# Two transformer layers on one core: 33-column local attention, with the score products moved to the head of the loop pass and the large products cut into four column groups

## The chip, the cores and the metric

The kernel runs on one NeuronCore of one Trainium2 chip, in one launch. The metric is the device time of that launch in microseconds (us). The program of before was timed three times: 3730.7, 3734.0 and 3735.7 us, so the median is 3734.0 us. A separate execution was taken with the hardware profiler; all durations below are from that one.

Five engines work side by side and wait for each other through semaphores: TensorE (PE: matrix products and transposes, out of SBUF into PSUM; its weight loads have a row of their own, PEld), VectorE (DVE), ScalarE (ACT), GpSimd (POOL) and the queue that issues DMAs (SP).

## The reference, cut to what matters

The input is 16 sequences of 256 tokens with 128 features, in float32. Two layers come one after another; each is an attention part and a feed-forward part, each added to a residual stream:

- layer 0: causal attention with 16 heads, then a mixture of low-rank experts whose gates come from each sequence's first token
- layer 1, attention part: retention with rotary positions, a gate and an output product
- layer 1, feed-forward part: itself a stack of six blocks of local attention and a gated MLP. The change lies here.

One of the six blocks computes, in the reference's words cut short:

```python
x = attn_layer(shift_tokens(x), Wqkv[i], ...) + x    # 16 heads of 64, q and k normalised, scaled rotary
#   sim[i, j] = 8 * q_i . k_j, for the 33 keys j = i-32 .. i; softmax; times v; times Wo
x = ffn_layer(shift_tokens(x), ln_g[i], ...) + x     # layernorm, W1 (128 -> 2 x 341), a * gelu(gate), W2 (341 -> 128)
```

`shift_tokens` takes the upper 64 features from the token before. A query sees its own key and the 32 before it, hence 33 columns of scores.

## The kernel before, in words

The whole stream stays in SBUF, features on the partitions. The function `layers` (from line 1087) runs the six blocks. For each engine it writes out a program of its own; the order of the instructions on an engine is the order of the Python code.

**The attention part** of a block goes through 16 sequences x 2 tiles of 128 tokens x 2 halves of 8 heads: 64 steps. The steps are software-pipelined: the call `iteration(j, ...)` does the first stage of step j, the second of step j-1 and so on up to five steps back; `live(lag)` says whether the step `lag` back exists, `n(lag)` its number, and `at(j, lag, size)` which of `size` buffers it uses. A loop (`Fori`, line 1143) goes through sequences 2 to 14 of a block; one pass of it holds the four steps of a sequence, so it has 13 passes in a block, and the steps ahead of it and behind it are written out. On PE one step issues, in this order:

- `project(1)` (line 1372): the 128 tokens' keys, one product of a 128x128 stationary operand (the tokens) with 512 moving columns (the weights)
- on every second step a transpose of a finished result (line 1474); `turn_probabilities` (line 1391): four 128x128 transposes
- `spin(1)` (line 1379): four transposes of the rotated keys; `project(0)`: the queries, as the keys; `spin(0)`: four transposes of the rotated queries
- `apply_probabilities` (line 1415): 14 or 16 products with a stationary operand of 32 columns and 128 moving columns
- `values` twice (line 1434): 16 products with a stationary operand of 32 columns and 256 moving columns
- `scores` of the step before (line 1453): 32 products, 64 rows deep, 32 stationary and up to 64 moving columns; it waits for the queries and keys that ACT has copied out of PSUM

A float32 product is recorded as two matmuls in the profile, each with its weight load; a transpose is one. Where the stationary operand has 32 columns, it occupies one of four column groups of the PE array, and products in different groups can be at work at once. A row of the profile shows the part of the array that is used: `128*128` is the full array, `128*32` a column group, `64*32` half of one in depth.

**The MLP part** takes the 4096 tokens in eight chunks of 512. On PE, `chunk` (from line 1484) turns the next chunk (four transposes, line 1332), makes six products `up` (line 1352; 114 stationary columns, 512 moving), three products `down` (line 1361; 114 deep, 128 stationary columns, 512 moving), and turns a chunk back (four transposes, line 1340). Six of a block's eight chunks lie in a loop of two chunks a pass (line 1158). In the last chunk stand the products that make the next block's weights (line 1294) and the next block's first two projections (`first_projections`, line 1304).

The other engines follow: ACT squares the projections, copies out of PSUM and takes exponents; DVE rotates, sums, subtracts maxima; POOL adds and scales. Who waits for whom is set by hand through semaphores counted per step (`passed(n(lag))`).

Of the kernel before, what the change touches and what calls it, by code (L numbers as in the profile page):

```python
# [45 lines left out]
INNER = WH * WD  # L46
HALF = 8
STEPS = TILES * (WH // HALF)
# [22 lines left out]
def passed(count):  # L71
    return count + 1


def keep_clock(nc, bank, weights, columns, count):
    for _ in range(count):
        nc.tensor.matmul(bank[:, 0:P], weights[:], columns[:], start=True, stop=True)


# [1000 lines left out]
def layers(nc, sem, sb, h, xT, spare0, spare1, banks, ident, centre_w, mean_w, wqk, wv, wo, wvo, base, scl, tab, keep, w1, w2, col,  # L1080
# [70 lines left out]
    def at(j, lag, size):  # L1151
        return (j - lag) % size
# [27 lines left out]
    with nc.Block() as block:  # L1180
# [105 lines left out]
        def _(pe):  # L1286
# [11 lines left out]
            def first_projections(layer):  # L1298
                pe.wait_ge(S["fused_taken0"], passed(layer * 2 + 2))
                pe.wait_ge(S["fused_taken1"], passed(layer * 2 + 2))  # L1300
                pe.wait_ge(S["shifted"], passed(layer * B * TILES * 2 + 2))
                pe.sem_inc(sem("gate"), 1)
                for i in (1, 0):
                    nc.tensor.matmul(banks[:, i, :], xs[0][:], wqk[:, i * INNER:i * INNER + C],
                                     start=True, stop=True).then_inc(S["qk"], 1)

            def one_layer(layer):
# [36 lines left out]
                def up(c, k, m, early=False):  # L1344
                    pair = UP[(k + m) % 2]
                    if m == 0:
                        pe.wait_ge(M["normed"], passed(done + c + 1))
                    if not early:
                        pe.wait_ge(M["made"], passed((done + c) * MG + m - 1))
                    pe.sem_inc(sem("gate"), 1)  # L1350
                    for vg in range(2):
                        last = nc.tensor.matmul(banks[0:MC, pair[vg], :], w1[:, 2 * m + vg, :], nm[k],  # L1352
                                                start=True, stop=True)
                    last.then_inc(M["up"], 1)

                def down(c, k, groups=range(MG)):
                    pe.wait_ge(M["residual"], finished(layer, c - 1))
                    for m in groups:
                        pe.wait_ge(M["made"], passed((done + c) * MG + m + 1))
                        pe.sem_inc(sem("gate"), 1)  # L1360
                        last = nc.tensor.matmul(banks[:, DOWN[k], :], w2[:, m, :], hid[k][m],  # L1361
                                                start=(m == 0), stop=(m == MG - 1))
                    if m == MG - 1:
                        last.then_inc(M["down"], 1)

                def iteration(j, seq, n, live, final):
# [4 lines left out]
                    def project(i):  # L1371
                        nc.tensor.matmul(banks[:, i, :], x[:], wqk[:, i * INNER + hh * C:i * INNER + (hh + 1) * C],  # L1372
                                         start=True, stop=True).then_inc(S["qk"], 1)

# [65 lines left out]
                    def scores():  # L1440
                        pe.wait_ge(S["q_ready"], passed(n(1)))
                        pe.wait_ge(S["k_ready"], passed(n(1)))
                        if live(2):
                            pe.wait_ge(S["centred"], passed(n(2)))
                        pe.sem_inc(sem("gate"), 1)
                        tk, hk = ((j - 1) % STEPS) // 2, (j - 1) % 2
                        queries = qT[at(j, 1, 2)]
                        for g in range(NPAIR):
# [13 lines left out]
                        last.then_inc(S["scored"], 1)  # L1462

                    if live(0):
                        if live(1):
# [41 lines left out]
                    if live(3):  # L1507
                        values(0)
                        values(1)
                    if live(1):  # L1510
                        scores()
                    if tail and j == 2:
# [564 lines left out]
```

## Time and profile before

| what | value |
|---|---|
| time, median of three runs | 3734.0 us |
| the profiled execution: its time / its span | 3731.1 us / 3729.1 us |
| PE busy | 3592.4 us, 96% of the span |
| DVE / POOL / ACT busy | 3003.0 us (81%) / 2592.7 us (70%) / 2450.6 us (66%) |
| granted clock of TensorE, mean | 0.995 of full speed |
| where the six blocks lie | from 554 us on |

Busy time is the time in which at least one instruction of the engine is open. On PE the ends are modelled, and one matmul begins while the one before is still open; so what a piece of work costs on PE is read here from the start of one group to the start of the next (the timeline), not from busy time. The profiled execution was 2.9 us faster than the median of the runs.

### The profile page before, as it was taken

What the parts mean: (1) busy time and instruction counts of PE and PEld (TensorE: products, weight loads), DVE (VectorE), ACT (ScalarE), POOL (GpSimd) and SP (SyncE); (2) the same over time, 40 slices, a digit from 0 to 9 for tenths busy, and PEclk for the clock granted to TensorE, in tenths of its full rate; (3) what the DMA queues carried; (4) which work ended last, traced back from release to release, by engine and by line L of the source; (5) the groups of instructions that cost most, each with busy time, mean ns of one, the idle gap of its engine ahead of it and who ended that gap; (6) DMA issues with size and microseconds to landing.
All of it is one profiled execution on the core that took longest, in us unless ns stands there. A gap on an engine that the chain in (4) does not pass through costs nothing.

```text
span 3729.1 us, 155713 instructions
## 1 busy us (share of the span) xinstructions
PE 3592.4 (96%) x61911; PEld 2338.1 (63%) x61911; DVE 3003.0 (81%) x5780; ACT 2450.6 (66%) x5476; POOL 2592.7 (70%) x2646
## 2 busy tenths in 40 slices
PE   8999999999999999999999999999999999999999
PEld 5666666666656666556666466666466665566664
DVE  6886668888778888678888588887788886788885
ACT  7885666777647777457777367776477774576763
POOL 4552338888648888468888288886488884688882
PEclk9999999999999999999999999999999999999999
DMA  2000000000000000000000000000000000000000
GB/s 80 0 0 1 0 0 2 0 6 0 2 24 1 0 6 0 25 2 0 6 0 1 24 2 0 6 0 2 24 1 0 6 0 25 2 0 6 0 1 23
DMA packets 11849, 26.00 MB, mean 7 GB/s; under 512 B 2396, under 2 KB 6664, under 8 KB 10896
## 3 DMA queue, kind: packets, MB, share of 16 engines
q1 hardware_dynamic: 11664, 23.36, 1.8%
q8 instruction: 137, 2.24, 0.2%
q14 instruction: 48, 0.39, 0.0%
HBM read 21.26 MB, written 2.10 MB: 6 GB/s over the span
## 4 chain that ended last, share of the span: by engine, by line
PE 80%; POOL 2%; issue 2%; ACT 1%; DVE 1%; POOLq 0%; ACTq 0%; DVEq 0%
PE banks L1372 19%; PE banks L1434 18%; PE banks L1415 9%; PE banks L1379 9%; PE banks L1453 8%; PE banks L1352 7%; PE banks L1391 4%; PE banks L1361 3%; POOL w_t L1239 1%; PE banks L1340 1%; PE banks L1474 1%; PE banks L1294 0%; POOL w_t L1246 0%; PE banks L1332 0%; DVE w_t L1571 0%
## 5 line engine op out<-in xcount | busy, mean ns | idle before, releaser
L1571 DVE TENSOR_TENSOR w_t<-banks,w_tab 128x512 f32<-128x512 f32 x1536 | 972.7, 675 | 108.4 <-ACT w_sq L1746 105.9
L1239 POOL TENSOR_TENSOR w_t<-w_t 128x512 f32<-128x512 f32 x768 | 983.0, 1280 | 101.6 <-DVE w_t L1571 101.6
L1372 PE MATMUL banks<-w_qk,w_xs 128*128 128x512 f32 x1512 | 806.9, 615 | 36.4 <-issue 31.6
L1434 PE MATMUL banks<-w_vo,w_xv 128*32 128x256 f32 x12288 | 820.9, 382 | 0.0
L1746 ACT ACTIVATE w_sq<-banks 128x512 f32<-128x512 f32 x768 | 459.1, 599 | 520.3 <-PE banks L1372 495.3
L1434 PEld LDWEIGHTS banks<-w_vo,w_xv 128*32 128x32 f32 x12288 | 450.0, 111 | 185.7 <-issue 7.7
L1379 PEld LDWEIGHTS banks<-ident,w_t 128*128 128x128 f32 x3072 | 368.3, 140 | 230.3 <-issue 226.2
L1575 DVE TENSOR_REDUCE w_ss<-w_sq 128x16 f32<-128x1024 f32 x384 | 468.3, 1220 | 36.7 <-ACT w_sq L1746 10.1
L1379 PE MATMUL banks<-ident,w_t 128*128 128x128 f32 x3072 | 461.7, 273 | 14.8 <-POOL w_t L1246 13.5
L1255 POOL TENSOR_TENSOR w_pr<-w_fold,w_keep 128x512 f32<-128x512 f32 x384 | 454.1, 1183 | 0.5
L1780 ACT ACTIVATE w_us<-banks 128x512 f32<-128x512 f32 x768 | 411.6, 585 | 46.0 <-PE banks L1434 46.0
L1269 POOL TENSOR_TENSOR w_fold<-w_fold,w_tot 128x264 f32<-128x264 f32 x384 | 241.7, 629 | 270.1 <-DVE w_tot L1666 270.1
L1415 PE MATMUL banks<-w_us,w_prT 128*32 128x128 f32 x11520 | 421.4, 279 | 4.7 <-ACT w_prT L1796 4.7
L1246 POOL TENSOR_TENSOR w_t<-w_t,w_rn 128x512 f32<-128x512 f32 x384 | 400.1, 1042 | 8.8 <-ACT w_rn L1753 8.8
L1453 PEld LDWEIGHTS banks<-w_kT,w_qT 64*32 64x32 f32 x24576 | 264.2, 105 | 172.1 <-issue 172.0
L1415 PEld LDWEIGHTS banks<-w_us,w_prT 128*32 128x32 f32 x11520 | 316.5, 110 | 70.4 <-issue 69.8
L1453 PE MATMUL banks<-w_kT,w_qT 64*32 64x64 f32 (+1 forms) x24576 | 326.3, 221 | 16.0 <-ACT w_qT L1822 15.8
L1263 POOL TENSOR_TENSOR w_fold<-w_fold,w_rn 128x264 f32<-128x264 f32 x384 | 242.7, 632 | 129.9 <-DVE w_fold L1653 115.6
L1391 PEld LDWEIGHTS banks<-ident,w_pr 128*128 128x128 f32 x1536 | 184.9, 141 | 152.2 <-issue 151.4
L1372 PEld LDWEIGHTS banks<-w_qk,w_xs 128*128 128x128 f32 x1512 | 227.0, 189 | 80.3 <-issue 59.4
L1772 ACT ACTIVATE logv<-banks,m_col 114x512 f32<-114x512 f32 x144 | 98.9, 687 | 256.5 <-PE banks L1352 256.5
L1352 PE MATMUL banks<-logv,m_w 128*114 128x512 f32 x576 | 266.7, 596 | 0.0
(218 smaller groups left out, 5608.5 us busy)
## 6 DMA issues: line engine op xcount, KB each, us to landing
w_qk<-w_qk_in SPq DMA_DIRECT2D x6, 1024.0 KB, 4.9
w_v<-w_v_in SPq DMA_DIRECT2D x6, 512.0 KB, 5.8
w_o<-w_o_in SPq DMA_DIRECT2D x6, 512.0 KB, 6.4
m_w<-m_w_in SPq DMA_DIRECT2D x6, 342.0 KB
xT<-x_in SPq DMA_DIRECT2D x4, 512.0 KB, 6.1
out<-kept SPq DMA_DIRECT2D x8, 256.0 KB, 2.0
m_w<-m_w_in SPq DMA_DIRECT2D x6, 171.0 KB
r_tab<-r_tab_in SPq DMA_DIRECT2D x1, 512.0 KB
```

The source lines that it names most:

```text
L1239: nc.gpsimd.tensor_tensor(half, half, t2[b][:, i * C:(i + 1) * C], ALU.add).then_inc(S[added], 1)
L1255: nc.gpsimd.tensor_tensor(pr[at(j, 3, 2)][:], seen, keep[:].unsqueeze(2).broadcast_to([P, 2, HALF, WIN]), ALU.mult)\
L1352: last = nc.tensor.matmul(banks[0:MC, pair[vg], :], w1[:, 2 * m + vg, :], nm[k], start=True, stop=True)
L1372: nc.tensor.matmul(banks[:, i, :], x[:], wqk[:, i * INNER + hh * C:i * INNER + (hh + 1) * C], start=True, stop=True).then_inc(S["qk"], 1)
L1379: last = nc.tensor.transpose(banks[:, 3 + i, g * P:(g + 1) * P], source[:, lo:lo + P], ident[:])
L1415: last = nc.tensor.matmul(banks[WIN * w:WIN * (w + 1), 7, 0:P], prT[:, 2 * par + s, WIN * w:WIN * (w + 1)], rhs, start=(hv == 0 and par + ...
L1434: last = nc.tensor.matmul(banks[WIN * g:WIN * (g + 1), UBANK[a], lo:lo + 2 * P], x[:, WIN * w:WIN * (w + 1)], wvo[:, first:first + 2, :].r ...
L1453: last = nc.tensor.matmul(score_slots(par)[WIN * w:WIN * (w + 1), g, 2 + skip:2 + 2 * WIN], queries[rows, g, WIN * w:WIN * (w + 1)], kT[ro ...
L1571: nc.vector.tensor_tensor(turned, source, table.unsqueeze(1).broadcast_to([P, HALF, 2, WD // 2]), ALU.mult).then_inc(S[name], 1)
L1575: nc.vector.tensor_reduce(ss[b][:], sq[:].rearrange("p a h d -> p (a h) d"), AX, ALU.add)\
L1746: nc.scalar.activation(sq[:, i].rearrange("p h d -> p (h d)"), banks[:, i, :], ACT.Square)\
L1780: nc.scalar.activation(us[at(j, 3, 4)][:, 2 * a:2 * a + 2].rearrange("p w a n -> p (w a n)"), banks[:, UBANK[a], :], ACT.Copy).then_inc(S[ ...
```

## The change

One new function, `by_columns`, and two edits in the PE program of `layers`; no other engine's instructions, semaphores or buffers are touched.

1. The call of `scores` moves from the end of `iteration` to its head, and everything in it shifts by one step: `n(1)` becomes `n(2)`, `at(j, 1, 2)` becomes `at(j, 2, 2)`. The products are the same, for the same step; they now stand behind the loop's branch and not ahead of it.
2. Every product with 512 moving columns in `layers` (projections, `first_projections`, `up`, `down`) goes through `by_columns`: the stationary operand is cut into groups of 32 columns (for `up` three of 32 and one of 18), the moving operand into two halves of 256 columns, so that one product becomes eight.

```diff
+def by_columns(nc, out, weights, moving, start=True, stop=True):
+    count, width = weights.shape[-1], moving.shape[-1]
+    for at in range(0, width, 256):
+        for lo in range(0, count, 32):
+            hi = min(lo + 32, count)
+            last = nc.tensor.matmul(out[lo:hi, at:at + 256], weights[:, lo:hi], moving[:, at:at + 256],
+                                    start=start and at == 0, stop=stop and at + 256 >= width)
+    return last
...
                     def project(i):
-                        nc.tensor.matmul(banks[:, i, :], x[:], wqk[:, i * INNER + hh * C:i * INNER + (hh + 1) * C],
-                                         start=True, stop=True).then_inc(S["qk"], 1)
+                        by_columns(nc, banks[:, i, :], x[:], wqk[:, i * INNER + hh * C:i * INNER + (hh + 1) * C]).then_inc(S["qk"], 1)
...
                     def scores():
-                        pe.wait_ge(S["q_ready"], passed(n(1)))
-                        pe.wait_ge(S["k_ready"], passed(n(1)))
-                        if live(2):
-                            pe.wait_ge(S["centred"], passed(n(2)))
+                        pe.wait_ge(S["q_ready"], passed(n(2)))
+                        pe.wait_ge(S["k_ready"], passed(n(2)))
+                        if live(3):
+                            pe.wait_ge(S["centred"], passed(n(3)))
                         pe.sem_inc(sem("gate"), 1)
-                        tk, hk = ((j - 1) % STEPS) // 2, (j - 1) % 2
-                        queries = qT[at(j, 1, 2)]
+                        tk, hk = ((j - 2) % STEPS) // 2, j % 2
+                        queries = qT[at(j, 2, 2)]
...
+                    if live(2):
+                        scores()
                     if live(0):
                         if live(1):
                             pe.wait_ge(S["k_rotated"], passed(n(1) * 2))
...
                     if live(3):
                         values(0)
                         values(1)
-                    if live(1):
-                        scores()
```

What PE's program holds around the end of a pass of the attention loop, before (w_vo and w_xv belong to `values`, w_kT and w_qT to `scores`, w_qk and w_xs to the projections; REGISTER_ALU and COMPARE_AND_BRANCH at L1143 are the loop's own, and what follows them is the first step behind the loop):

```order
L1372 MATMUL banks<-w_qk,w_xs 128x512
L1379 MATMUL banks<-ident,w_t 128x128 x4
L1415 MATMUL banks<-w_us,w_prT 32x128 x16
L1425 REGISTER_ALU
L1434 MATMUL banks<-w_vo,w_xv 32x256 x16
L1453 MATMUL banks<-w_kT,w_qT 32x64 x32
L1143 REGISTER_ALU
L1143 COMPARE_AND_BRANCH
L1372 MATMUL banks<-w_qk,w_xs 128x512
L1474 MATMUL banks<-ident,w_y 128x128
L1391 MATMUL banks<-ident,w_pr 128x128 x4
L1379 MATMUL banks<-ident,w_t 128x128 x4
```

The same place in the changed program, whose lines have other numbers (L85 is `by_columns`, L1440 `values`, L1459 `scores`):

```order
L85 MATMUL banks<-w_qk,w_xs 32x256 x8
L1385 MATMUL banks<-ident,w_t 128x128 x4
L1421 MATMUL banks<-w_us,w_prT 32x128 x16
L1431 REGISTER_ALU
L1440 MATMUL banks<-w_vo,w_xv 32x256 x16
L1153 REGISTER_ALU
L1153 COMPARE_AND_BRANCH
L1459 MATMUL banks<-w_kT,w_qT 32x64 x32
L85 MATMUL banks<-w_qk,w_xs 32x256 x8
L1482 MATMUL banks<-ident,w_y 128x128
L1397 MATMUL banks<-ident,w_pr 128x128 x4
L1385 MATMUL banks<-ident,w_t 128x128 x4
```

The sequence of the products is the same; the loop's branch has moved from behind `scores` to ahead of it. One projection of 512 columns has become eight products of 32 by 256, with transposes over the full array right ahead of it or right behind it.

In the MLP's loop, PE's program before, from the first `down` product of a chunk to the next chunk's transposes (logv with m_w is `up`, norm with m_w is `down`, ident with logv or norm are the transposes):

```order
L1361 MATMUL banks<-norm,m_w 128x512
L1349 REGISTER_ALU
L1352 MATMUL banks<-logv,m_w 114x512 x2
L1337 REGISTER_ALU
L1340 MATMUL banks<-ident,logv 128x128 x4
L1359 REGISTER_ALU
L1361 MATMUL banks<-norm,m_w 128x512
L1359 REGISTER_ALU
L1361 MATMUL banks<-norm,m_w 128x512
L1328 ISA
L1332 MATMUL banks<-ident,norm 128x128 x4
```

And after, from the last of the `up` products of that chunk on:

```order
L85 MATMUL banks<-logv,m_w 32x256 x3
L85 MATMUL banks<-logv,m_w 18x256
L1346 REGISTER_ALU
L1349 MATMUL banks<-ident,logv 128x128 x4
L1367 REGISTER_ALU
L85 MATMUL banks<-norm,m_w 32x256 x8
L1367 REGISTER_ALU
L85 MATMUL banks<-norm,m_w 32x256 x8
L1337 ISA
L1341 MATMUL banks<-ident,norm 128x128 x4
```

Nothing changes places; the transposes, which use the full array, now stand between products in column groups.

## Rows read from the trace of the kernel before

**Rows 1.** The page: busy time of each engine, granted clock, chain by line.
```profile
PE 3592.4 (96%) x61911; PEld 2338.1 (63%) x61911; DVE 3003.0 (81%) x5780; ACT 2450.6 (66%) x5476; POOL 2592.7 (70%) x2646
...
PEclk9999999999999999999999999999999999999999
...
PE banks L1372 19%; PE banks L1434 18%; PE banks L1415 9%; PE banks L1379 9%; PE banks L1453 8%; PE banks L1352 7%; PE banks L1391 4%; PE banks L1361 3%; POOL w_t L1239 1%; PE banks L1340 1%; PE banks L1474 1%; PE banks L1294 0%; POOL w_t L1246 0%; PE banks L1332 0%; DVE w_t L1571 0%
```

**Rows 2.** PE's waits: for whom; us in total, times, longest.
```profile
PE banks L1372 <- issue: 31.6, 74, 0.5
...
PE banks L1453 <- ACT w_qT L1822: 15.8, 12, 1.3
```

**Rows 3.** Timeline of PE, one attention step: start, us open, line, tiles, form, count.
```profile
2013.74 1.12 PE L1372 MATMUL banks<-w_qk,w_xs 128*128 128x512 f32 x2
2014.70 0.60 PE L1391 MATMUL banks<-ident,w_pr 128*128 128x128 f32 x4
2015.14 0.60 PE L1379 MATMUL banks<-ident,w_t 128*128 128x128 f32 x4
2015.58 1.02 PE L1372 MATMUL banks<-w_qk,w_xs 128*128 128x512 f32 x2
2016.44 0.60 PE L1379 MATMUL banks<-ident,w_t 128*128 128x128 f32 x4
2016.97 1.08 PE L1415 MATMUL banks<-w_us,w_prT 128*32 128x128 f32 x32
2017.87 1.91 PE L1434 MATMUL banks<-w_vo,w_xv 128*32 128x256 f32 x32
2019.70 0.86 PE L1453 MATMUL banks<-w_kT,w_qT 64*32 64x64 f32 x64
2020.60 1.10 PE L1372 MATMUL banks<-w_qk,w_xs 128*128 128x512 f32 x2
```

**Rows 4.** Timeline of PE in layer 0: column groups followed by transposes.
```profile
203.47 0.64 PE L457 MATMUL banks<-a_prT,a_v 128*32 128x256 f32 x8
203.93 0.61 PE L457 MATMUL banks<-a_prT,a_ones 128*32 128x256 f32 x8
204.36 0.40 PE L457 MATMUL banks<-a_prT,a_v 128*32 128x128 f32 x8
204.58 0.40 PE L457 MATMUL banks<-a_prT,a_ones 128*32 128x128 f32 x8
204.91 0.66 PE L411 MATMUL banks<-ident,a_pr 128*128 128x128 f32 x4
205.40 0.61 PE L401 MATMUL banks<-a_w,a_x 128*128 128x128 f32 x4
```

**Rows 5.** Groups by line and shape: count; busy us, mean ns; idle before.
```profile
L1372 PE MATMUL banks<-w_qk,w_xs 128*128 128x512 f32 x1512 | 806.9, 615 | 36.4 <-issue 31.6 <-DVE w_t L1571 1.3
...
L1352 PE MATMUL banks<-logv,m_w 128*114 128x512 f32 x576 | 266.7, 596 | 0.0
...
L1361 PE MATMUL banks<-norm,m_w 114*128 114x512 f32 x288 | 136.5, 593 | 0.0
```

**Rows 6.** Timeline of PE, one chunk of the MLP's loop.
```profile
2085.11 3.60 PE L1352 MATMUL banks<-logv,m_w 128*114 128x512 f32 x8
2088.55 1.02 PE L1361 MATMUL banks<-norm,m_w 114*128 114x512 f32 x2
...
2091.13 0.60 PE L1340 MATMUL banks<-ident,logv 128*128 128x128 f32 x4
2091.57 1.88 PE L1361 MATMUL banks<-norm,m_w 114*128 114x512 f32 x4
...
2093.72 3.60 PE L1352 MATMUL banks<-logv,m_w 128*114 128x512 f32 x8
```

**Rows 7.** Timeline of PE at the end of a loop pass.
```profile
767.47 0.86 PE L1453 MATMUL banks<-w_kT,w_qT 64*32 64x64 f32 x64
768.76 1.10 PE L1372 MATMUL banks<-w_qk,w_xs 128*128 128x512 f32 x2 [0.44 <-issue]
```

**Rows 8.** DMA queues, 560 to 631 us: packets, MB, share of 16 engines.
```profile
q8 instruction: 12, 0.20, 1.1%
```

**Rows 9.** DMA queues, 635 to 960 us (the loop's later passes): the only queue.
```profile
q1 hardware_dynamic: 408, 0.53, 0.6%
```

More of the change, by code:

```diff
@@ L1303, in first_projections @@
                 for i in (1, 0):
-                    nc.tensor.matmul(banks[:, i, :], xs[0][:], wqk[:, i * INNER:i * INNER + C],
-                                     start=True, stop=True).then_inc(S["qk"], 1)
+                    by_columns(nc, banks[:, i, :], xs[0][:], wqk[:, i * INNER:i * INNER + C]).then_inc(S["qk"], 1)
             def one_layer(layer):
@@ L1351, in up @@
                     for vg in range(2):
-                        last = nc.tensor.matmul(banks[0:MC, pair[vg], :], w1[:, 2 * m + vg, :], nm[k],
-                                                start=True, stop=True)
+                        last = by_columns(nc, banks[0:MC, pair[vg], :], w1[:, 2 * m + vg, :], nm[k])
                     last.then_inc(M["up"], 1)
@@ L1360, in down @@
                         pe.sem_inc(sem("gate"), 1)
-                        last = nc.tensor.matmul(banks[:, DOWN[k], :], w2[:, m, :], hid[k][m],
-                                                start=(m == 0), stop=(m == MG - 1))
+                        last = by_columns(nc, banks[:, DOWN[k], :], w2[:, m, :], hid[k][m], m == 0, m == MG - 1)
                     if m == MG - 1:
@@ L1371, in project @@
                     def project(i):
-                        nc.tensor.matmul(banks[:, i, :], x[:], wqk[:, i * INNER + hh * C:i * INNER + (hh + 1) * C],
-                                         start=True, stop=True).then_inc(S["qk"], 1)
+                        by_columns(nc, banks[:, i, :], x[:], wqk[:, i * INNER + hh * C:i * INNER + (hh + 1) * C]).then_inc(S["qk"], 1)
                     def spin(i, name):
```

## The prediction, made before the changed kernel ran

> **What bounds the kernel now.** I read the busy times and the chain first: PE is open for 96% of the span, at a granted clock of full speed (2.4 GHz) in every slice, and the chain runs through PE's lines nearly alone, the projections at L1372 ahead with 19% [rows 1]. Then PE's waits: over the whole run only 15.8 us go to ACT's queries and 31.6 us, in 74 waits, to "issue", where nothing that another engine did held it back [rows 2]. So in the attention steps and in the MLP loop PE is never short of input; what is added to its work comes out one for one, and the other engines (81%, 70%, 66%) gain slack. Then the timeline of one step, read from start to start [rows 3]: project(1) 0.96 us, transposes 0.44 and 0.44, project(0) 0.86, the transposes after it 0.53, apply 0.90, values 1.83, scores 0.90; together 6.86 us, without a gap.
>
> **What a product costs in column groups.** The trace has the new shape already: values is 16 products of 32 columns by 256 [rows 3], and layer 0 has it too, eight matmuls from 203.93 to 204.36 us [rows 4]. Eight matmuls are four products times two passes, so two rounds in which all four groups work take 0.43 us, a round 0.215. A product cut by the change has eight pieces, 16 matmuls, four rounds: 0.86 us. The uncut product takes 0.86 us (project(0) from 2015.58 to 2016.44) [rows 3], and in the MLP four of them take 3.44 us, also 0.86 each [rows 6]. The cut itself gains and costs nothing.
>
> **What the changes of array shape cost.** Four transposes take 0.44 us when another full-array operation follows, 0.53 when apply's column groups follow [rows 3]: +0.09 us for going in. The first two rounds behind such a change take 0.46 (203.47 to 203.93) and not 0.43 [rows 4]: +0.03. Going out: values' eight rounds should take 1.72 us and take 1.83 [rows 3], +0.11; in layer 0 eight matmuls of 128 columns take 0.22 when more follow and 0.33 when transposes follow [rows 4], +0.11 again. The first four transposes behind it take 0.49 (204.91 to 205.40) [rows 4] and not 0.44, +0.05. One trip from the full array into column groups and back thus costs 0.12 + 0.16 = 0.28 us. Before, a step has one way in and one way out; with the change both projections are islands in column groups between transposes.
>
> **The attention steps.** L1372 is recorded 1512 times [rows 5]; at two matmuls a product and two products a step that is 378 steps.
> - project(0) has full-array transposes on both sides: the whole trip, +0.28 us.
> - project(1) comes behind scores, which already differ in shape, so a change of shape is paid there today: 0.96 us and not 0.86 [rows 3], 0.10 of start-up. Entering column groups costs 0.03 of start-up where the matmuls are ready in the queue. Here they aren't: scores use up 64 matmuls in 0.90 us, 14 ns each [rows 3], as fast as they come, and the fourth group's first matmul is the seventh in the program, some 0.10 us after the first. So the start-up is 0.03 to 0.10 instead of 0.10; the way out, 0.16, is new. Sum +0.09 to +0.16; I take +0.14, near the upper end, because the queue has run empty there. No row shows a change from half-depth groups (64*32) to full-depth groups (128*32). It could cost up to 0.09 less than the one to the full array, as both are 32 wide; the way from values to scores, between the same two shapes, costs the full 0.11, so I leave it, but keep the end.
> Per step +0.42 us (ends 0.28 and 0.44), times 378: +159 us (106 to 166).
>
> Feeding is no bound elsewhere: 16 matmuls at 14 ns are 0.22 us against 0.86 of work. The Trainium skill, "TensorE: Matmul & The Clock Gate" (section "Wait — 56ns, not 53.3ns?"), tells of a decode setting in which the sequencer spends about 62 ns on each matmul; by it a cut product would take 16 x 0.062 = 0.99 us and the sum would be higher by 0.13 x 1188, some 154 us. The 14 ns of rows 3 don't agree with that setting here.
>
> **The MLP.** A chunk takes 8.61 us (2085.11 to 2093.72) [rows 6], all of it PE's (no idle ahead of L1352 and L1361) [rows 5]. With the change its two sets of transposes lie between column groups: two trips, +0.56 us. 36 chunks lie in the loop (six in each of six blocks): +20 us. Outside the loop the products mostly follow each other; some three changes of shape in each block's tail, +2 us. Where the other work waits for these products (ACT's gelu) it is released 0.1 to 0.2 us later, with PE still the later one. +22 us (17 to 27).
>
> **The moved scores.** The sequence of products stays; only the loop's branch changes places. At the end of a pass scores begin at 767.47 and the projection at 768.76, 1.29 us [rows 7], inside a pass 0.90 [rows 3]: 0.39 us lost at each edge, since scores drain the queue and PE's sequencer has nothing issued ahead while it does the loop's bookkeeping. A block has 12 edges between 13 passes, 72 in all: 28 us, which fits the 31.6 us in 74 waits of rows 2. Behind the change the bookkeeping stands after values, whose 32 matmuls last 1.83 us and are issued ahead, so it is hidden, and scores' own waits come later than that. If it were not hidden, the gain would be nothing. -28 us (-31 to 0).
>
> **Sum.** 159 + 22 - 28 = +153 us. The profiled execution took 3731.1 us; with the change 3884. It lies 2.9 us under the median of the runs, so I predict 3887 us, 4.1% slower. About 0.2% (7 us) is what a measurement of this kernel can tell from no change.
>
> **Rivals.**
> 1. *The loop no longer fits where PE holds its instructions.* In 71 us of straight code 12 packets of 16 KB are fetched for instructions [rows 8]; in the loop's later passes none [rows 9]. So a pass of four steps is held. Its size grows: a step of rows 3 has 144 matmuls and as many loads, the change adds 28 of each, about 19%. If that is too much, each edge waits for a packet: 1.1% of 16 engines over 71 us, by 12, is 1.04 us. Then +159 + 22 + 72 x 1.04 = +256, some 3990 us, less what values cover. Against: only one size is seen to fit, nothing shows the limit is near. [...]
> 2. *The changes of shape cost nothing between a full array and column groups of the same depth; then it gets faster.* What I read as their price would be something that today's places have in common, say the wait for a copy out of PSUM. Then project(1)'s start-up goes, 0.10 x 378 = -38 us, and the edges, -28: 3734 - 66 = 3668 us. It decides at 0.053 us for one way in or out (three new ones in a step, four in a chunk: 1278 of them against 66 us). Against: 0.12 and 0.16 were read at two places each whose neighbours wait for different things, in two layers.
> 3. *The four groups don't run together.* Then a product takes 16 x 0.215 = 3.4 us and the program about 6.8 ms. Values' 32 matmuls in 1.83 us speak against it; only that the moving operand is the same for all four groups is new.
> 4. *The full price of feeding*: each product slower by the 0.10 us of project(1)'s start, because the queue holds less time ahead: +0.10 x 1188 = 119 more, about 4006 us. Against: PE works 0.86 us on what is sent in 0.22.
>
> **How the numbers follow.** The forecast with its own ends (106 + 17 - 31 = +92 to 166 + 27 - 0 = +193, that is 3826 to 3927) gets 0.88; rival 1 gets 0.04, rival 2 0.04, rival 3 0.01, rival 4 0.03. The lowest end needs the unseen cheap change of shape, so the range that holds 8 in 10 is 3840 to 3930. Faster by over 0.2%: 0.03 (rival 2, less the case in which it comes out near its threshold); within 0.2%: 0.01; slower: 0.96.
>
> **What would show it.** In the changed profile a step should be about 7.28 us: project(0) to the next transposes 1.0 us and not 0.86, the transposes ahead of it 0.53, those behind it 0.58 (0.49 plus the way into apply); project(1) to the next transposes 1.05 to 1.12. Sixteen matmuls of 128*32 in bursts with four rounds of 0.215. A chunk of the MLP 9.2 us. The wait "issue" of 0.44 us at each edge gone, and not come back ahead of scores. PE's granted clock unchanged; ACT, DVE and POOL with the same busy times and more idle. The prediction is wrong if a step is under 7.1 us (then the price of a change of shape is), over 7.4 (feeding), or if an edge shows more than 0.2 us (instructions).

## The result, and the profile after

The changed kernel takes 3858.1 us (median of three runs, 3857.7 to 3859.6) against 3734.0 before: a ratio of 1.0337, with an interval of 1.0317 to 1.0357. It is 124 us slower; the prediction was 3887 us, 153 slower, in a range of 3840 to 3930. The profiled execution took 3859.6 us with a span of 3857.6, 128.5 us above the span of before.

From the page of the changed kernel, the lines that answer to those of [rows 1] and [rows 5], with the instruction queue's packets:

```profile
PE 3757.7 (97%) x78711; PEld 2445.8 (63%) x78711; DVE 2947.2 (76%) x5780; ACT 2500.2 (65%) x5476; POOL 2596.7 (67%) x2646
...
PEclk9999999999999999999999999999999999999999
...
q8 instruction: 182, 2.98, 0.3%
...
L85 PE MATMUL banks<-w_qk,w_xs 128*32 128x256 f32 x12288 | 821.6, 385 | 5.2 <-DVE w_t L1577 1.4
```

PE's busy time has grown by 165 us and the span by 128.5. The other engines have as many instructions as before (DVE 5780, ACT 5476, POOL 2646). PE's waits in the changed kernel (for whom; us in total, times, longest), the first of the list:

```profile
PE banks L1349 <- issue: 16.7, 12, 2.4
PE banks L1459 <- ACT w_qT L1828: 14.4, 12, 1.2
PE banks L1385 <- POOL w_t L1256: 10.7, 13, 1.9
...
PE banks L1482 <- ACT w_y L1791: 6.9, 12, 1.0
```

The 31.6 us of "issue" in 74 waits, which headed the list of [rows 2], are gone, and no such wait has come up at `scores`; the "issue" that now heads the list lies in the tails, the stretches between a block's attention and its MLP, and was 18.3 us before. The timeline of PE, one attention step of the changed kernel, to be laid beside [rows 3]:

```profile
2017.93 1.07 PE L85 MATMUL banks<-w_qk,w_xs 128*32 128x256 f32 x16
2018.94 0.66 PE L1397 MATMUL banks<-ident,w_pr 128*128 128x128 f32 x4
2019.43 0.60 PE L1385 MATMUL banks<-ident,w_t 128*128 128x128 f32 x4
2019.96 1.07 PE L85 MATMUL banks<-w_qk,w_xs 128*32 128x256 f32 x16
2020.96 0.66 PE L1385 MATMUL banks<-ident,w_t 128*128 128x128 f32 x4
2021.55 1.08 PE L1421 MATMUL banks<-w_us,w_prT 128*32 128x128 f32 x32
2022.44 1.91 PE L1440 MATMUL banks<-w_vo,w_xv 128*32 128x256 f32 x32
2024.28 0.86 PE L1459 MATMUL banks<-w_kT,w_qT 64*32 64x64 f32 x64
2025.17 1.07 PE L85 MATMUL banks<-w_qk,w_xs 128*32 128x256 f32 x16
```

From start to start: project(1) 1.01 us (0.96 before), transposes 0.49 (0.44), transposes 0.53 (0.44), project(0) 1.00 (0.86), transposes 0.59 (0.53), apply, values and scores as before. The step lasts 7.24 us and not 6.86.

In every second step a single transpose of a finished result stands behind project(1), before:

```profile
2006.93 1.10 PE L1372 MATMUL banks<-w_qk,w_xs 128*128 128x512 f32 x2
2007.86 0.27 PE L1474 MATMUL banks<-ident,w_y 128*128 128x128 f32 x1
```

and after, behind the last line of the fence above:

```profile
2026.17 0.33 PE L1482 MATMUL banks<-ident,w_y 128*128 128x128 f32 x1
```

There the uncut projection takes 0.93 us and the cut one 1.00. And one chunk of the MLP's loop, beside [rows 6]:

```profile
2158.57 3.65 PE L85 MATMUL banks<-logv,m_w 128*32 128x256 f32 x64
2162.05 1.04 PE L85 MATMUL banks<-norm,m_w 114*32 114x256 f32 x16
...
2167.21 0.66 PE L1341 MATMUL banks<-ident,norm 128*128 128x128 f32 x4
2167.79 3.65 PE L85 MATMUL banks<-logv,m_w 128*32 128x256 f32 x64
```

It lasts 9.22 us and not 8.61.

By stages, read in both traces from the starts of PE's matmuls and summed over the six blocks: attention (first to last matmul of a block's `scores`) 434.8 us a block before and 453.2 after on the mean, +111 in all; the tail between the last scores and the MLP's loop -9; the six chunks of the MLP's loop 51.6 and 55.2 a block, +22; what follows them up to the next block's first scores +1; the stretch ahead of the first block's scores +4. The sum is 129, the spans differ by 128.5.

The -9 of the tails was in no term. The table of stretches over a tail (start and end in us, length, busy us of PE with its instructions, of PEld, DVE, ACT and POOL, then the granted clock as a share of full speed, DMA share, GB/s), the second block's tail before:

```profile
1518.00:1548.00 30.00, 24.82 (x345) 15.91 (x346) 10.93 (x40) 12.60 (x23) 10.73 (x13) 0.89 0.01 2
```

and after:

```profile
1566.00:1592.00 26.00, 21.48 (x432) 13.63 (x428) 12.22 (x48) 11.70 (x20) 7.77 (x10) 1.00 0.01 3
```

Before, every tail has at least one stretch in which PE is granted 1.2 and not 2.4 GHz (the six tails stand at 0.89 to 0.93), eight such stretches in all; after, three of the six have one (0.93), and three stand at 1.00. What it costs is seen in one line, the values at the end of that tail, before:

```profile
1536.27 2.92 PE L1434 MATMUL banks<-w_vo,w_xv 128*32 128x256 f32 x32
```

and after:

```profile
1577.88 1.94 PE L1440 MATMUL banks<-w_vo,w_xv 128*32 128x256 f32 x32
```

### The profile page after: what moved, and what is told of

Read it like the earlier page. It is cut to its first block, busy times and chain, and to the rows that moved or that the text cites. A ratio compares the mean times of both kernels' runs of the same rounds, so it can differ in the third digit from the quotient of the medians.

```text
span 3857.6 us, 189391 instructions
## 1 busy us (share of the span) xinstructions
PE 3757.7 (97%) x78711; PEld 2445.8 (63%) x78711; DVE 2947.2 (76%) x5780; ACT 2500.2 (65%) x5476; POOL 2596.7 (67%) x2646
## 4 chain that ended last, share of the span: by engine, by line
PE 83%; issue 1%; POOL 1%; ACT 1%; DVE 0%; ACTq 0%; POOLq 0%; DVEq 0%
PE banks L85 30%; PE banks L1440 18%; PE banks L1385 10%; PE banks L1421 9%; PE banks L1459 7%; PE banks L1397 5%; PE banks L1482 1%; PE banks L1349 1%; PE banks L1341 1%; PE banks L1304 0%; DVE w_t L1577 0%; ACT w_sq L1752 0%; POOL w_t L1249 0%; POOL w_t L1256 0%; PE banks L1331 0%
## 5 line engine op out<-in xcount | busy, mean ns | idle before, releaser
L85 PE MATMUL banks<-w_qk,w_xs 128*32 128x256 f32 x12288 | 821.6, 385 | 5.2 <-DVE w_t L1577 1.4
L1440 PE MATMUL banks<-w_vo,w_xv 128*32 128x256 f32 x12288 | 814.4, 380 | 0.0
L1440 PEld LDWEIGHTS banks<-w_vo,w_xv 128*32 128x32 f32 x12288 | 447.5, 110 | 182.2 <-issue 2.6
L1385 PE MATMUL banks<-ident,w_t 128*128 128x128 f32 x3072 | 483.2, 280 | 11.7 <-POOL w_t L1256 10.7
L85 PEld LDWEIGHTS banks<-w_qk,w_xs 128*32 128x32 f32 x12288 | 335.7, 109 | 236.4 <-issue 86.9
L1786 ACT ACTIVATE w_us<-banks 128x512 f32<-128x512 f32 x768 | 441.5, 588 | 60.2 <-PE banks L1440 38.2
L1385 PEld LDWEIGHTS banks<-ident,w_t 128*128 128x128 f32 x3072 | 339.7, 141 | 178.5 <-issue 177.6
L1459 PEld LDWEIGHTS banks<-w_kT,w_qT 64*32 64x32 f32 x24576 | 264.1, 105 | 170.2 <-issue 170.0
L1459 PE MATMUL banks<-w_kT,w_qT 64*32 64x64 f32 (+1 forms) x24576 | 326.0, 221 | 14.4 <-ACT w_qT L1828 14.4
L85 PE MATMUL banks<-logv,m_w 128*32 128x256 f32 (+1 forms) x4608 | 269.1, 380 | 0.0
L1802 ACT ACTIVATE w_prT<-banks 128x512 f32<-128x512 f32 x384 | 229.3, 597 | 34.2 <-PE banks L1397 26.8
```

What stands on the lines that cost most here:

```text
L85: last = nc.tensor.matmul(out[lo:hi, at:at + 256], weights[:, lo:hi], moving[:, at:at + 256], start=start and at == 0, stop=stop and at + ...
L1385: last = nc.tensor.transpose(banks[:, 3 + i, g * P:(g + 1) * P], source[:, lo:lo + P], ident[:])
L1440: last = nc.tensor.matmul(banks[WIN * g:WIN * (g + 1), UBANK[a], lo:lo + 2 * P], x[:, WIN * w:WIN * (w + 1)], wvo[:, first:first + 2, :].r ...
L1459: last = nc.tensor.matmul(score_slots(par)[WIN * w:WIN * (w + 1), g, 2 + skip:2 + 2 * WIN], queries[rows, g, WIN * w:WIN * (w + 1)], kT[ro ...
L1786: nc.scalar.activation(us[at(j, 3, 4)][:, 2 * a:2 * a + 2].rearrange("p w a n -> p (w a n)"), banks[:, UBANK[a], :], ACT.Copy).then_inc(S[ ...
```

## The experiments

The theory, called the price of a change of shape: a product cut into column groups takes as long as the uncut one, and what is paid is each change between the full array and column groups. The rivals have letters in some of the expectations: A, the moved scores gain nothing; C, the cut itself costs, by its pieces, wherever the product stands; D, an island among full-array work costs nothing; F, the price of feeding in full at the product behind scores. All times below are medians; ratios and differences to before are taken beside runs of the kernel before on the same chip, whose medians lie between 3731.8 and 3733.4 us, so that a difference between two kernels from different chips is uncertain by some 2 us. An edge is the place where one pass of PE's attention loop ends and the next begins.

### Edit 1 alone: scores at the head

The second edit is left out; the call of `scores` moves as in the diff of the change.

> The first edit alone: scores stand at the head of the loop pass, every product is whole (128 columns by 512). Theory (the loop's bookkeeping on PE is hidden behind the values, 72 edges): the 272 ns from the last matmul of scores to the projection, mean over 372 steps, falls to about 187, as in the changed kernel; 372 x 0.085 = 32 us less, 3702 us. Rival A (the bookkeeping is only moved and shows up ahead of scores, or the gain in the changed kernel came with the cut products): 3734 us, no change. Rival B (what the tails of the six blocks lost less of in the changed kernel, 9 us at half the granted clock, belongs to this edit): some 3693 us, with fewer stretches at half the clock between the attention loop and the MLP loop.

3695.1 us, ratio 0.9900 (0.9883 to 0.9916): 37.6 us faster than before, and faster than the changed kernel by 163. Rival A falls. A block's attention takes 429.6 us and not 434.8: 5.2 us for 12 edges, 0.43 each, 31 us in all. Of the rest, some 8 us come from the tails (three stretches at half clock, not eight), and some 3 go at the start.

### Edit 2 alone: the products cut, scores left at the end

> The second edit alone: every product of 512 columns in the layers goes through the column groups, scores stay at the end of the loop pass. Theory: the changed kernel plus the edges, 3858 + 32 = 3890 us, with 0.4 us of wait at each of 72 edges. Rival A: 3858 us, edges are worth nothing once the products are cut, because the sequencer has more to issue anyway.

3896.6 us, 1.0438 (1.0421 to 1.0456). The changed kernel is 38.5 us faster than this one, so edit 1 is worth the same with and without edit 2. PE's waits have the wait at the edge again, now at the cut projection:

```profile
PE banks L85 <- issue: 31.5, 75, 0.5
```

### Edit 1 with one part of edit 2

Three kernels: `by_columns` for the keys' projection alone, for the queries' alone, for the MLP and the first projections alone. The first of them:

```diff
...
                     def project(i):
-                        nc.tensor.matmul(banks[:, i, :], ...).then_inc(S["qk"], 1)
+                        if i == 1:
+                            by_columns(nc, banks[:, i, :], ...).then_inc(S["qk"], 1)
+                        else:
+                            nc.tensor.matmul(banks[:, i, :], ...).then_inc(S["qk"], 1)
...
```

Keys:

> Scores at the head; of the products only the keys' projection, right behind scores, is cut. Theory (a price for each change of the array's shape: the way in from scores is paid already, its start-up falls by about 0.08 us, the way out into the transposes costs 0.11 + 0.06): +0.10 us in each of 378 steps over the kernel with the first edit alone, about 3702 + 37 = 3739 us. Rival F (feeding: the fourth group's first matmul comes 0.10 us late): +0.14, 3755 us. Rival C (the price lies in the eight pieces as such, the same for every product): half of what both projections cost, +0.20, 3776 us.

Queries:

> Scores at the head; of the products only the queries' projection, between transposes on both sides, is cut. Theory (price by change of shape: 0.094 + 0.024 on the way in, 0.113 + 0.056 on the way out, 0.007 in the product): +0.295 us in each of 378 steps over the kernel with the first edit alone, about 3702 + 111 = 3813 us. Rival C (the price lies in the eight pieces as such): +0.20, 3776 us. Rival D (the shape costs nothing where both sides are 128 rows deep): 3702 us.

MLP and first projections:

> Scores at the head; of the products only those of the MLP (up, down) and the first projections in its last chunk are cut. Theory (two trips through the column groups in each of 36 chunks of the loop, 0.5 us a chunk; 0.8 us in each block's last chunk): the MLP loop 46.4 us in a block and not 43.4, together +22 us over the first edit alone (3695), 3717 us. Rival C (the pieces as such): nine products a chunk at 0.2 us each, +65 us, 3760 us. Rival E (ACT's gelu has slack and takes it up): 3695 us.

Measured: 3738.5 us (1.0015, 1.0005 to 1.0024), 3800.0 (1.0179, 1.0162 to 1.0196) and 3716.1 (0.9956, 0.9939 to 0.9973). Over edit 1 alone that is +43, +105 and +21; together 169, and the changed kernel lies 163 over it. The same product, with the same pieces, costs 105 us between transposes and 43 behind scores: the cut itself is not the price (C and D fall), its neighbours are, and the full price of feeding (F) isn't there.

### Half as many pieces

The changed kernel with `range(0, width, 512)` and 512 moving columns for each group: four pieces for a product, and not eight.

> The changed kernel with column groups of 512 moving columns: four pieces for a product instead of eight. If the price is the change of shape between the full array and column groups, the number of pieces doesn't matter: 3858 us, as the changed kernel, within 8. Rival C (each piece costs something by itself, at its issue or its start): half the pieces, half of the price, 163 / 2 us less: some 3777. Rival: the longer first piece of each group makes the ends of the four groups lie further apart, a few us more.

3860.8 us, 1.0344 (1.0327 to 1.0361): the changed kernel's time. The number of pieces costs nothing, which rules out C by another way.

### A change of shape without a cut, and its control

Ahead of the uncut queries' projection stand four products of 32 stationary and 16 moving columns, one in each column group; in the control, one of 128 by 16 over the full array. Their results are written over by the projection.

```diff
...
+                        for lo in range(0, P, 32):
+                            nc.tensor.matmul(banks[lo:lo + 32, 0, 0:16], x[:, lo:lo + 32], wqk[:, 0:16], start=True, stop=True)
                         project(0)
...
```

> The kernel with scores at the head and all products whole, and ahead of each queries' projection four extra products of 32 columns by 16, one in each column group, into the bank that the projection then overwrites; no wait is added. It measures the change of shape by itself. Theory (each change drains the array: 0.094 in, 0.024 at the first round, 0.094 out, 0.10 start-up of the whole product behind it, and some 0.05 for two short rounds): +0.36 us in each of 378 steps, 3695 + 136 = 3831 us. Rival D (shape is free, the 0.09 and 0.11 were waits of today's neighbours): two short rounds, +0.05 to 0.10, at most 3733 us.

The control:

> Control to the kernel with four tiny column-group products: in the same place one extra product of the full 128 columns by 16 moving columns, the same arithmetic. Theory: no change of shape, so only two short matmuls, each held by its load of 128 columns, 0.10 to 0.20 us a step, 3733 to 3771 us, well under the column groups' 3831. Rival D: the same time as the tiny column groups.

Measured 3837.3 us (1.0284, 1.0267 to 1.0301) and, the control, 3775.9 (1.0118, 1.0101 to 1.0135): +142 and +81 over edit 1 alone. The control cost more than its bounds. So the time of the first alone isn't the price of a change of shape; the timelines tell the parts. PE, column groups:

```profile
2015.59 0.60 PE L1389 MATMUL banks<-ident,w_t 128*128 128x128 f32 x4
2016.12 0.26 PE L1502 MATMUL banks<-w_qk,w_xs 128*32 128x16 f32 x8
2016.30 1.12 PE L1382 MATMUL banks<-w_qk,w_xs 128*128 128x512 f32 x2
2017.27 0.60 PE L1389 MATMUL banks<-ident,w_t 128*128 128x128 f32 x4
```

PE, the control:

```profile
2018.84 0.60 PE L1389 MATMUL banks<-ident,w_t 128*128 128x128 f32 x4
2019.27 0.29 PE L1501 MATMUL banks<-w_qk,w_xs 128*128 128x16 f32 x2
2019.42 1.11 PE L1382 MATMUL banks<-w_qk,w_xs 128*128 128x512 f32 x2
2020.36 0.60 PE L1389 MATMUL banks<-ident,w_t 128*128 128x128 f32 x4
```

The transposes ahead take 0.53 us in the one and 0.43 in the other: the way into column groups, 0.09 to 0.10, is paid for the change of shape alone. By medians over the 378 steps the small products take 0.19 and 0.14. But the projection behind them takes 0.96 and 0.94, where it takes 0.86 behind transposes [rows 3]: behind a short product, a long one starts late in the control too. So this pair shows the price of going in and only 0.02 to 0.10 for coming out; that price rests on the transposes behind a cut product.

### The turned probabilities ahead of the keys' projection

Edit 1 alone, with the four transposes of `turn_probabilities` moved between scores and project(1), so that what starts up behind scores is a short transpose and not the projection.

> Scores at the head, all products whole; the four transposes of the probabilities move ahead of the keys' projection, right behind scores, so that the first operation in the full array behind the change of shape is a transpose. Theory: start-up 0.056 us in place of 0.10, so -0.045 us a step, 3695 - 16 = 3679 us, faster than both kernels. Rival W (the probabilities come from POOL too late for it: PE waits ahead of them, and the keys are late for the next engine): 3695 us or more.

3724.4 us, 0.9975 (0.9966 to 0.9985): 29 us slower than edit 1 alone, where 16 faster was expected. The start-up did move, as the timeline of PE shows (transposes 0.49 us behind scores):

```profile
2017.35 0.65 PE L1401 MATMUL banks<-ident,w_pr 128*128 128x128 f32 x4
2017.84 1.02 PE L1382 MATMUL banks<-w_qk,w_xs 128*128 128x512 f32 x2
2018.92 0.63 PE L1389 MATMUL banks<-ident,w_t 128*128 128x128 f32 x4
```

but the projection, 0.86 us of work, is followed after 1.08 us (1.14 on the mean of the steps in this order). The keys are now projected 0.49 us later, and the transposes behind them wait for POOL, as the first of PE's waits says (as a matmul counts as open past its 0.86 us, the list shows a part of the waiting only):

```profile
PE banks L1389 <- POOL w_t L1256: 27.8, 72, 1.9
```

(13.7 us in 19 waits with edit 1 alone). In the other half of the steps, where the transpose of a result stands between, the projection takes 0.86 us. PE's order has little room: a chain through POOL stands right behind the keys.

### The cut keys' projection ahead of scores

Edit 1 and the keys in column groups, with project(1) moved ahead of `scores`, right behind values, whose shape is the same.

> The kernel with edit 1 and the keys' projection in column groups (e3, 3738 us), with that projection moved ahead of scores, so that it stands right behind values, which are column groups of the same depth. If the price of e3 is the change of shape, this projection has none of its own: it costs four rounds of 0.215 us, 0.86, against the 0.96 that the uncut one takes behind scores in the kernel with edit 1 alone (3695 us), and the transposes now follow scores, with a start-up of some 0.06. Sum about -0.03 us a step, 372 times -11: 3684 us, 54 under e3. Rival: scores stand 0.86 us later in the step, and DVE, which takes them, becomes late; then PE waits for its copy, and the time is 3700 or more. If cutting itself costs (rival C), it is at or over 3715.

3689.4 us, 0.9884 (0.9868 to 0.9901): 49 under the same product behind scores, and 6 under edit 1 alone (11 expected). PE's timeline:

```profile
2018.47 1.91 PE L1447 MATMUL banks<-w_vo,w_xv 128*32 128x256 f32 x32
2020.19 1.05 PE L85 MATMUL banks<-w_qk,w_xs 128*32 128x256 f32 x16
2021.17 0.78 PE L1466 MATMUL banks<-w_kT,w_qT 64*32 64x32 f32 x60
```

Values take 1.72 us with a product of their own shape behind them, and not 1.84: eight rounds of 0.215 with no way out. The way out to scores stands at the projection (0.98). The same cut product costs 43 us or gains 6, by its neighbours alone. A part of the gain went into PE's waits for POOL's w_t (21.9 us and not 13.7).

### A loop pass of two sequences

A test of the prediction's rival 1: edit 1 alone, with eight steps and not four in a pass of PE's attention loop.

```diff
...
+            with eng.Fori(0, (B - 4) // 2) as i:
+                for s in range(2):
+                    for j in range(STEPS):
+                        one(j, i * 2 + 2 + s, lambda lag: True)
+            for j in range(STEPS):
+                one(j, B - 2, lambda lag: True)
...
```

> Edit 1 alone (3695 us), with PE's attention loop holding two sequences a pass, so that a pass has some 2400 instructions instead of some 1200 (the changed kernel's has some 1440); sequence 14 is written out behind the loop. A test of my rival 1, that a pass that doesn't fit is fetched again in each pass. If a pass of this size is still held: no instruction packets in the later passes, 36 edges fewer of a kind that costs nothing, 3690 to 3698 us. If it isn't held: some 10 to 20 packets more in each of 36 passes, and, where PE waits 1 us at each edge, 3695 + 36 = 3731 us; with the fetch hidden behind values, 3695 with packets.

3848.8 us, 1.0316 (1.0299 to 1.0334): 154 us over edit 1 alone, four times what was expected for a pass that isn't held. The six passes of a block have five edges between them, 30 in all and not 36, so this is 5.1 us an edge. The instruction queue from 635 to 960 us (packets, MB, share of 16 engines), where [rows 9] had none:

```profile
q8 instruction: 60, 0.98, 1.2%
```

some ten packets a pass, and PE's waits:

```profile
PE banks L1473 <- issue: 101.2, 41, 3.1
```

The timeline of PE at one edge, and then the stretch around it (its columns as above, with the clock at 0.80):

```profile
654.81 1.91 PE L1454 MATMUL banks<-w_vo,w_xv 128*32 128x256 f32 x32
659.44 0.85 PE L1473 MATMUL banks<-w_kT,w_qT 64*32 64x64 f32 x64 [2.73 <-issue]
660.30 1.60 PE L1392 MATMUL banks<-w_qk,w_xs 128*128 128x512 f32 x2
661.69 0.42 PE L1496 MATMUL banks<-ident,w_y 128*128 128x128 f32 x1
661.90 1.06 PE L1411 MATMUL banks<-ident,w_pr 128*128 128x128 f32 x4
662.76 1.06 PE L1399 MATMUL banks<-ident,w_t 128*128 128x128 f32 x4
```

```profile
656.00:664.00 8.00, 5.26 (x92) 3.65 (x84) 3.97 (x10) 2.97 (x8) 4.04 (x5) 0.80 0.02 4
```

Values cover 1.84 us of the fetch; 2.73 us of waiting are left, and behind it the clock falls to half, so that the projection takes 1.39 us and not 0.96, the transposes 0.86 and not 0.44. So rival 1's mechanism is real, and its limit lies between the changed kernel's pass, which is held (no q8 packets from 640 to 960 us), and one twice as large as before. Counted in matmuls and loads, these are 4 x 344 = 1376 and 8 x 288 = 2304 instructions (172 and 144 matmuls a step). The Trainium skill, "Runtime: NRT & Kernel Launch" (section "Instruction fetch mechanics"), gives PE a store of 2048 instructions. That lies between the two, so the trace agrees with it as far as two sizes can. The price that the prediction gave to an edge of this kind, 1.04 us, was far too low.

### The wait in the tail filled

The kernel with the keys ahead of scores, and 16 transposes of the identity into a free bank in each tail, where PE waits 2.3 us for the MLP's first chunk.

```diff
...
                     if tail and j == 1:
+                        pe.wait_ge(S["u_taken"], passed(n(4) * 2 - 1))
+                        pe.sem_inc(sem("gate"), 1)
+                        for _ in range(16):
+                            nc.tensor.transpose(banks[:, 2, 0:P], ident[:], ident[:])
                         turn_back(0)
...
```

> The kernel with the keys' projection ahead of scores (e9, 3689 us), and in each block's tail, where PE waits 2.3 us for the first chunk of the MLP, 16 transposes of the identity into a bank that is free by then (16 x 0.109 = 1.7 us; they leave some 0.6 us of the wait and hold nothing up). A test of whether the stretches at half clock in the tails follow from PE's wait there. If so: none or nearly none of them in the six tails, which last 20.5 us and not 20.5 to 23.8; 131.2 - 6 x 20.5 = 8 us less, 3681 us. Rival: the stretches come whatever PE does in that wait (or the shorter waits of 0.97 and 0.78 behind it bring them): 3689 us, with as many of them.

3679.7 us, 0.9863 (0.9847 to 0.9880), the lowest time here: 52 us under the kernel before, 178 under the changed one. Five of the six tails now last 20.5 us, at full clock, and one, with a stretch at half clock, 22.2; without the filling four had such stretches. PE's timeline in the first tail:

```profile
990.17 1.91 PE L1519 MATMUL banks<-ident 128*128 128x128 f32 x16
992.64 0.68 PE L1350 MATMUL banks<-ident,logv 128*128 128x128 f32 x4 [0.56 <-issue]
```

The stretch over that tail, without the filling (the kernel with the keys ahead of scores), at a clock of 0.86:

```profile
986.00:1010.00 24.00, 19.21 (x285) 11.98 (x281) 9.58 (x36) 9.90 (x18) 7.92 (x10) 0.86 0.00 1
```

and with it:

```profile
982.00:1006.00 24.00, 20.80 (x390) 14.15 (x382) 11.47 (x42) 12.47 (x25) 11.93 (x14) 1.00 0.01 2
```

The waits of 0.97 and 0.78 us are still there; with the wait of 2.3 us cut to 0.56 all but one of the falls in the tails are gone. That speaks for the long wait as their cause. The stretches are read from one profiled execution of each kernel, but the mean granted clock says the same in every run: 0.992 or 0.993 in the four runs without the filling, 0.997 in the four with it. The two kernels lie 43.9 and 52.1 us under their own runs of before, 8 us apart, though the intervals of their ratios overlap (0.9868 to 0.9880). The spans of the two profiled executions differ by 8.6 us: the shorter tails account for 6.5 (131.2 and 124.6), and the blocks' attention for 2.5, with two stretches at half clock in its first steps where there are five without the filling.

## Why the prediction was right, and where it wasn't

| term | predicted | that part alone | seen in the trace |
|---|---|---|---|
| queries' projection | +106 | +105 | 0.29 us a step (0.28) |
| keys' projection | +53 | +43 | 0.11 us a step (0.14) |
| MLP and first projections | +22 | +21 | 9.22 us a chunk (9.2) |
| moved scores | -28 | -38 | 0.43 us an edge (0.39), and the tails |
| sum | +153 | +131 (these four added) | +128.5 by spans, +124 by medians |

- **The cut product costs what the uncut one did**: right. With no way in or out of its own it takes four rounds of 0.215 us (0.87 us for a `down` product that stands between products in column groups); the number of pieces doesn't count.
- **The way in and the way out**: right for the queries, part by part. Transposes ahead 0.53 (0.53 forecast), project(0) 1.00 (1.0), transposes behind 0.59 (0.58).
- **The keys' projection**: the step that failed is the start-up. The prediction charged up to 0.10 us because scores would leave the queue empty and the fourth group's first matmul would come late. Nothing of it is there: both projections last 1.00 to 1.01 us, though one stands behind scores and the other behind transposes that are long in the queue. In the single records of the trace the first matmuls of the four groups start 7, 13 and 20 ns behind the first of all, and the second round 240 ns behind it, in both places (medians of 372 and 378; 216 ns from then on, the 0.215 of the forecast, and its 0.03 of start-up). Without that term the step of [rows 3] pays +0.10 us (0.05 at the projection, 0.05 at the transposes), a step with the single transpose behind the projection a little more (0.07 and 0.06); the mean is 0.11. That makes the term some 40 us by the trace, and 43 by its own run, and not 53. The end with a cheaper way from scores' half-depth groups can't be seen, as values to scores and scores to the projection cost what other changes do.
- **All steps pay**: not quite. The pieces of both projections add up to 146 us by their means over all steps; a block's attention grew by 23.7 us against edit 1 alone, 142 in all. In the first steps of a block PE waits for others, and a longer PE eats from those waits. With edit 1 alone the waits for ACT's w_qT and POOL's w_t are 15.6 and 13.7 us, in the changed kernel 14.4 and 10.7: 4 us less. The prediction had read in [rows 2] that 15.8 us go to ACT's queries and still let each step's price come out in full.
- **The moved scores**: right in mechanism, the wait is gone and hasn't come back; too small by 3 us, because the ordinary interval was taken as the 0.90 of [rows 3], which is at the long end (from scores to projection steps of the changed kernel take 0.76 to 0.89).
- **PE's clock unchanged**: wrong. A mean of 0.995 over 40 slices hides stretches at 1.2 GHz in the tails. They moved with the kernel's timing, and the changed kernel has fewer: -9 us in the tails. The +4 at the first block's start is only in part the clock's, as 2.2 us of it lie ahead of the first product that the change touches (551.80 and 554.04 us). Of the kernels here, the two with scores at the end have eight and nine such stretches in their tails, those with scores at the head one to six, so the gain goes with edit 1. That filling the wait took all but one away speaks for PE's long wait there as their cause. Why one wait of 2.3 us brings a fall and another of the same length doesn't is open, and so is why edit 1 has fewer.
- **ACT, DVE and POOL with the same busy times**: not so for two of them. ACT's busy time is 50 us longer and DVE's 56 shorter. ACT's instructions, one by one, take as long as before (2714 and 2717 us added up), so fewer of them overlap; none of it bounds the kernel, as PE's waits above show.
- **Rivals**: 2 (changes of shape cost nothing) falls with the queries (its dividing line, 66 us over 1278 changes, is 0.052 and not 0.053), 3 (groups one after another) with the rounds, 4 (feeding) with the keys. Rival 1 didn't come about at this size, and does at twice the pass.

The forecast is 29 us above the runs. By the traces 13 of it are the keys' start-up, 4 the waits at the blocks' starts, 3 the edges and 5 the tails and the first block's start, less 1 by which the MLP cost more; 4 more are the profiled executions, as that of the changed kernel lies 1.4 us above its median and that of before 2.9 below. That is 28 of the 29. Nearly all of the misses made the forecast too high, so it does not owe its place in the range to misses that cancel.

## What to carry to other kernels

On PE, count the changes between the full array and column groups, and not the pieces: a full-size product gains nothing from being cut, and pays 0.28 us for each island it makes; put next to work of its own shape, it costs nothing or gains. A loop edge belongs behind the longest work that is already issued, and a pass should stay well within what the engine holds, as one that isn't held lost 5 us at each edge. Two edits in one change hide each other: the better half here was worth -38 us and the worse +163.

## What the runs showed of the hardware that was not expected

- A full-array product of 16 columns among others costs 0.22 us a step by the timeline (81 us in 378 steps by the runs): 0.14 for itself and 0.08 at the long product behind it.
- A loop pass that isn't held costs 3.4 us of waiting an edge on the mean (101.2 us, 30 edges) with 1.84 us of work to cover it, and then, behind 23 of the 30, a stretch at half clock: 5.1 us an edge in all.
- PE's clock falls to 1.2 GHz behind some of the waits of 2.3 us in a program that is 96% busy; 16 transposes whose result nobody reads, in each of six such waits, were worth some 8 us.
- The price of a change of shape agrees with a rule of the Trainium skill, "TensorEngine Tiling (Array Packing)" (section "Key Properties"), that a change of the tiling drains the engine: here +0.09 to 0.10 us at the last work of the full array, and some +0.11 at the last of column groups, with 0.02 to 0.06 of start-up behind either.
